# First attention layer: every context addition on GpSimd, the output norm through a PSUM bank by ScalarE and VectorE, other stages moved

### Which function is being tuned?

```python
h = relu(layernorm(x))
# layer 0, per batch: H = 4 heads, Dh = 64, Nc = 8 blocks of 256 keys
scores = einsum('bhnd,bhjcd->bhnjc', q, kc) / sqrt(Dh)
scores = where(mask == 0, -10.0, clip(scores, -10.0, 10.0))
attn = softmax(scores, axis=-1)            # over the 256 keys of a block
ctx = einsum('bhnjc,bhjcd->bhnd', attn, vc)
out = ctx @ Wo.T + bo + h
out = (out - mean(out)) * rsqrt(var(out) + 1e-5) * gamma + beta
x = x + out
# layer 1: h = relu(layernorm(x)); graph attention with 4 heads; x = x + elu(...)
```

### Which lines change?

All context additions go to GpSimd. The output norm is (o - mean) * rstd by ScalarE, two tiles a chunk, from SBUF into the bank `pj`; VectorE multiplies by gamma in the bank and adds the residual (x plus beta) from the bank back into `o`. It now runs in the fourth stretch of the first pair. The statistics of the next x move from the fourth to the second stretch, its ReLU from the second pair's first stretch to the first pair's third, and the ReLU that rebuilds the residual o to the second pair's third stretch. The ring of residual tiles has three buffers instead of two, and its loads and GpSimd's beta and bias additions are placed anew. After the last batch the same norm alternates between two banks.

```diff
@@ -58,7 +58,7 @@
     C_B = PAIRS * C_PR
     CHUNKS = B * C_B
     SLOTS = 6
-    RING = 2
+    RING = 3
     S_K, S_Q = 8 * 16, 4 * 16
     with ExitStack() as ctx_:
...
@@ -174,15 +176,9 @@
             pr, c = divmod(rest, C_PR)
             return b, pr, c
-        def on_pool(ch):
-            b, pr, c = place(ch)
-            return pr == 0 and c >= NCH
-
         def added(ch):
-            mine = on_pool(ch)
-            count = sum(1 for k in range(ch + 1) if k % NCH and on_pool(k) == mine)
-            return (ctx_pool if mine else ctx_dve), count
+            return ctx_added, ch + 1 - (ch // NCH + 1)
         def columns(ch):
             b, pr, c = place(ch)
@@ -203,6 +199,9 @@
         def j_v(b, first):
             return j_qk0(b, first) + G_QK
+
+        def tail_bank(k):
+            return pj[:] if k % 2 == 0 else sc[:, 0, :]
         @block.sync
         def _(sp):
@@ -245,22 +244,31 @@
                         sp.dma_start(dst[0:D, hd, cols], src[mine, cols]).then_inc(done, 16)
                         sp.dma_start(dst[D:P, hd, cols], src[mine, cols]).then_inc(done, 16)
-            def stack_behind(t0, halves):
+            def load_ring(b, k):
+
+                if b > 1 or k >= RING:
+                    sp.wait_ge(pair_done, G_WO * (b - 1) + k - RING + 1)
+                sp.dma_start(xr[:, k % RING, :, :], rows_of(x, b - 1)[:, 2 * k:2 * k + 2, :]).then_inc(xr_in[k % RING], 16)
+
+            def stack_behind(t0, halves, ring_of):
+
+                def load_pairs(first_k, end_k):
+                    if ring_of:
+                        for k in range(first_k, end_k):
+                            load_ring(ring_of, k)
                 sp.wait_ge(behind_free, halves + 1)
                 sp.wait_ge(scores_ready, t0 + 3 * NT)
                 stack_q(slice(0, 3 * IW), q_begun)
+                load_pairs(3, 4)
                 sp.wait_ge(scores_ready, t0 + 3 * NT + NT // 2)
                 stack_k(slice(0, N // 2), k_begun)
+                load_pairs(4, 6)
                 sp.wait_ge(scores_ready, t0 + 4 * NT)
                 stack_k(slice(N // 2, N), k_stacked)
+                load_pairs(6, 7)
                 stack_q(slice(3 * IW, N), q_stacked)
-
-            def load_ring(b, k):
-
-                if b > 1 or k >= RING:
-                    sp.wait_ge(pair_done, G_WO * (b - 1) + k - RING + 1)
-                sp.dma_start(xr[:, k % RING, :, :], rows_of(x, b - 1)[:, 2 * k:2 * k + 2, :]).then_inc(xr_in[k % RING], 16)
+                load_pairs(7, 8)
             def batch(b, first, nxt):
                 if first:
@@ -269,18 +277,18 @@
                     sp.wait_ge(behind_free, j_wo(b) - G_V - G_QK + 1)
                 sp.dma_start(h[:], rows_of(x, b + 1 if nxt else b)).then_inc(x_in, 16)
                 if not first:
-                    for k in range(G_WO):
+                    for k in range(RING):
                         load_ring(b, k)
-                    sp.wait_ge(out_ready, b)
-                    sp.dma_start(rows_of(x1, b - 1), o[:]).then_inc(x1_stored, 16)
-                stack_behind(2 * JC * b * C_PR, j_qk1(b, first) + G_QK)
+                stack_behind(2 * JC * b * C_PR, j_qk1(b, first) + G_QK, b)
                 if first:
                     sp.wait_ge(mask_built, 2 * NT)
                 else:
+                    sp.wait_ge(out_ready, b)
+                    sp.dma_start(rows_of(x1, b - 1), o[:]).then_inc(x1_stored, 16)
                     sp.wait_ge(x1_stored, 16 * b)
                 sp.dma_start(o[:], rows_of(x, b)).then_inc(o_in, 16)
                 if nxt:
-                    stack_behind(JC * (2 * b + 1) * C_PR, j_qk0(b, first) + G_QK)
+                    stack_behind(JC * (2 * b + 1) * C_PR, j_qk0(b, first) + G_QK, 0)
             sp.wait_ge(group_free, 4 + G_TR + G_QK)
             stack_k(slice(0, N // 2), k_begun)
@@ -322,7 +330,7 @@
                 pool.wait_ge(normed, ch + 3)
                 if ch % NCH > 1:
                     pool.wait_ge(*added(ch - 1))
-                nc.gpsimd.tensor_tensor(columns(ch), columns(ch), part[:, ch % 2, :], ALU.add).then_inc(ctx_pool, 1)
+                nc.gpsimd.tensor_tensor(columns(ch), columns(ch), part[:, ch % 2, :], ALU.add).then_inc(ctx_added, 1)
             def add_bias(b, k):
@@ -330,10 +338,15 @@
                 pool.wait_ge(o_ready, b * NT + 2 * k + 2)
                 nc.gpsimd.tensor_tensor(rows, rows, spread(bo_r[:], 2), ALU.add).then_inc(bias_added, 1)
+            def loads(b, k):
+
+                mine = len(range(k % RING, G_WO, RING))
+                return (b - 1) * mine + k // RING + 1
+
             def add_beta(b, k):
                 rows = xr[:, k % RING, :, :]
-                pool.wait_ge(xr_in[k % RING], 16 * ((b - 1) * (G_WO // RING) + k // RING + 1))
+                pool.wait_ge(xr_in[k % RING], 16 * loads(b, k))
                 nc.gpsimd.tensor_tensor(rows, rows, spread(beta_r[:], 2), ALU.add).then_inc(beta_added, 1)
             def add_beta_last(k):
@@ -344,17 +357,17 @@
             for ch in range(CHUNKS):
                 b, pr, c = place(ch)
-                if ch >= 4 and (ch - 4) % NCH and on_pool(ch - 4):
+                if ch >= 4 and (ch - 4) % NCH:
                     add_part(ch - 4)
                 add_tiles(ch)
-                if pr == 0 and b and 17 <= c < 17 + G_WO:
-                    add_beta(b, c - 17)
+                if b and 25 <= ch % C_B < 25 + G_WO:
+                    add_beta(b, ch % C_B - 25)
                 if pr == 1 and b == B - 1 and 8 <= c < 8 + G_WO:
                     add_beta_last(c - 8)
-                if pr == 1 and 24 <= c < 24 + G_WO:
-                    add_bias(b, c - 24)
+                if pr == 1 and 20 <= c < 20 + G_WO:
+                    add_bias(b, c - 20)
             for ch in range(CHUNKS - 4, CHUNKS):
-                if ch % NCH and on_pool(ch):
+                if ch % NCH:
                     add_part(ch)
         @block.scalar
@@ -369,6 +382,13 @@
                 nc.scalar.activation(o[:, t, :], o[:, t, :], ACT.Relu, bias=shift_r[:, t:t + 1],
                                      scale=rstd_r[:, t:t + 1]).then_inc(o_ready, 1)
+
+            def post(k, to):
+
+                for i in range(2):
+                    t = 2 * k + i
+                    nc.scalar.activation(to[:, i * F:(i + 1) * F], o[:, t, :], ACT.Identity, bias=shift_o[:, t:t + 1],
+                                         scale=rstd_o[:, t:t + 1]).then_inc(post_normed, 1)
             def high_half(g, pr, src):
@@ -423,20 +443,29 @@
                     high_half(k, 1 - pr, pj[:])
                 if pr == 0 and c == 10 and not first:
                     make_rstd(2 * b, rstd_o)
-                if pr == 1 and c == 1 and nxt:
+                if pr == 0 and c == 17 and nxt:
                     act.wait_ge(kept, b + 1)
                     make_rstd(2 * b + 1, rstd_x)
-                if pr == 1 and 3 <= c < 3 + NT // 2 and nxt:
-                    if c == 3:
+                if pr == 0 and 19 <= c < 25 and nxt:
+                    if c == 19:
                         act.wait_ge(shift_ready, b + 2)
-                    make_h(2 * (c - 3))
-                    make_h(2 * (c - 3) + 1)
-                if pr == 1 and 21 <= c < 21 + NT // 2:
-                    if c == 21:
+                    for t in range(3 * (c - 19), min(3 * (c - 18), NT)):
+                        make_h(t)
+                if pr == 0 and c // NCH == 3 and not first:
+                    k = c % NCH
+                    if k == 0:
+                        act.wait_ge(shift_o_ready, b)
+                        act.wait_ge(behind_free, j_qk1(b, first) + G_QK + 1)
+                    else:
+                        act.wait_ge(pair_done, G_WO * (b - 1) + k)
+                    post(k, pj[:])
+                if pr == 1 and c // NCH == 2:
+                    k = c % NCH
+                    if k == 0:
                         act.wait_ge(o_in, 16 * b + 16)
                         act.wait_ge(kept, b + 1)
-                    make_o(2 * (c - 21))
-                    make_o(2 * (c - 21) + 1)
+                    make_o(2 * k)
+                    make_o(2 * k + 1)
             def step(ch):
@@ -473,6 +502,13 @@
             for ch in range(CHUNKS + 3):
                 step(ch)
             make_rstd(2 * B - 1, rstd_o)
+            act.wait_ge(shift_o_ready, B)
+            for k in range(G_WO):
+                if k == 0:
+                    act.wait_ge(behind_free, j_wo(B - 1) + G_WO + G_QK + G_WO + 1)
+                if k >= 2:
+                    act.wait_ge(pair_done, G_WO * (B - 1) + k - 1)
+                post(k, tail_bank(k))
         @block.vector
         def _(dve):
@@ -536,13 +572,6 @@
                 to = columns(ch) if first else part[:, ch % 2, :]
                 nc.vector.tensor_tensor(to, num[:, ch % 2, :], part[:, ch % 2, :], ALU.mult).then_inc(normed, 1)
-            def add_part(ch):
-
-                dve.wait_ge(normed, ch + 3)
```

(123 more changed lines are left out.)

### Where does the old version spend its time?

One profiled execution on the slowest core, in us unless ns is written; L12 is line 12 of the kernel. 1 busy time (PEld: TensorE's weight loads), 2 busy tenths in 40 slices (PEclk: granted clock), 3 DMA queues, 4 the chain that ended last, 5 costly groups with the idle time before them and its releaser, 6 DMA issues. The chain is left out here.

```text
span 4574.4 us, 73645 instructions
## 1 busy us (share of the span) xinstructions
PE 4272.2 (93%) x29744; PEld 1518.9 (33%) x29744; DVE 3914.8 (86%) x4059; ACT 2505.4 (55%) x4210; POOL 1628.4 (36%) x829
## 2 busy tenths in 40 slices
PE   6999899799899899989989989589999999999999
PEld 3334234234234323323323422233333333333332
DVE  7789888888888888888978879678988989898898
ACT  6786586587587577578668658333232232322220
POOL 1655654655565565565565567100000000000000
PEclk9999999999999999999999999899999999999999
DMA  7101111021021021020120120221120202212011
GB/s 262 33 15 52 49 31 51 15 65 51 14 66 52 10 70 44 10 77 17 35 79 14 39 62 18 77 75 52 42 83 20 75 20 84 63 36 80 19 57 29
DMA packets 261363, 233.42 MB, mean 51 GB/s; under 512 B 141856, under 2 KB 230304, under 8 KB 254880
## 3 DMA queue, kind: packets, MB, share of 16 engines
q1 hardware_dynamic: 261024, 228.70, 17.3%
HBM read 140.31 MB, written 38.01 MB: 39 GB/s over the span
## 5 line engine op out<-in xcount | busy, mean ns | idle before, releaser
L317 POOL TENSOR_TENSOR a_both<-a_e 128x1024 f32<-128x1024 f32 x512 | 1220.4, 2384 | 1244.6 <-PE a_den L754 851.8
L383 ACT ACTIVATE a_e<-a_e 128x1024 f32<-128x1024 f32 x1024 | 1061.2, 1055 | 576.6 <-DVE a_e L524 562.0
L1258 DVE SCALAR_TENSOR_TENSOR b_p<-b_r,b_q,b_mask 128x2048 f32<-128x2048 f32 x512 | 1185.0, 2347 | 150.3 <-PE b_den L1450 140.8
L524 DVE SCALAR_TENSOR_TENSOR a_e<-a_sc,a_limit 128x1024 f32<-128x1024 f32 x1024 | 1200.6, 1214 | 21.4 <-PE a_sc L731 19.2
L1446 PE MATMUL b_num<-b_p,b_u 128*32 128x512 f32 x8192 | 979.4, 595 | 17.2 <-DVE b_p L1258 17.2
L744 PE MATMUL a_num<-a_e,a_v 128*32 128x512 f32 x8192 | 983.4, 597 | 8.5 <-DVE a_part L537 2.6
L730 PE MATMUL a_sc<-a_q_st,a_kh_st 128*128 128x512 f16 x2048 | 789.7, 386 | 163.5 <-DVE a_e L524 154.0
L731 PE MATMUL a_sc<-a_q_st,a_kl_st 128*128 128x512 f16 x2048 | 786.2, 384 | 0.0
L407 ACT ACTIVATE a_part<-a_den 64x512 f32<-64x512 f32 x1024 | 607.0, 593 | 20.2
L1450 PE MATMUL b_den<-b_p,b_g 128*32 128x512 f32 x4096 | 533.5, 592 | 0.0
L537 DVE TENSOR_TENSOR a_part<-a_num,a_part 128x512 f32<-128x512 f32 x448 | 307.6, 687 | 238.1 <-ACT a_part L407 236.6
(11 more groups left out here) (131 smaller groups left out, 3258.8 us busy)
## 6 DMA issues: line engine op xcount, KB each, us to landing
b_r<-s_rows SPq DMA_DIRECT2D x32, 1024.0 KB, 6.7
a_kh_st<-a_k_hi SPq DMA_DIRECT2D x128, 128.0 KB, 2.3
a_kl_st<-a_k_lo SPq DMA_DIRECT2D x128, 128.0 KB, 2.3
a_h<-x SPq DMA_DIRECT2D x8, 2048.0 KB, 8.8
a_o<-x SPq DMA_DIRECT2D x8, 2048.0 KB, 8.8
b_hv<-x SPq DMA_DIRECT2D x32, 512.0 KB, 6.1
b_xr<-x SPq DMA_DIRECT2D x32, 512.0 KB, 4.1
out<-b_xr SPq DMA_DIRECT2D x32, 512.0 KB, 3.8
```

Of the source, the lines that this page charges most:

```text
L317: nc.gpsimd.tensor_tensor(both[:, ch % 2, :, :], e[:, s, :, :], e[:, s + 1, :, :], ALU.add).then_inc(both_ready, 1)
L383: nc.scalar.activation(tile, tile, ACT.Exp, scale=float(D) ** -0.5).then_inc(p_ready, 1)
L524: nc.vector.scalar_tensor_tensor(e[:, slot(at), :, :], sc[:, 2 * (jt % 2):2 * (jt % 2) + 2, :], -EDGE, spread(limit[:, jt % NT, ib * IW:(i ...
L1258: nc.vector.scalar_tensor_tensor(p[:, jt % PB, :], r[:, n, :], q[:, n, jt:jt + 1], mask[:, jt, :], ALU.max, ALU.mult).then_inc(p_ready, 1)
```

### How long did it take before?

| what | value |
|---|---|
| time, median of 3 (lowest, highest) | 4574.65 us (4574.14, 4574.97) |
| the profiled execution's own time; span of its trace | 4576.32 us; 4574.4 us |
| busy: PE, DVE, ACT, POOL | 4272.2 us (93%), 3914.8 us (86%), 2505.4 us (55%), 1628.4 us (36%) |
| context additions, 128x512: on DVE (line 544), on POOL (line 325) | 280 of 1352 ns, 168 of 1340 ns |
| granted TensorE clock, mean | 0.987 |

### What was predicted before the run?

TensorE was taken to bound stretches with a projection behind the attention, VectorE's work and waits the others. Terms 7 + 18 + 1 - 1 - 17 gave 8 us a batch, 56 over seven: 4518 us, 8 in 10 between 4465 and 4572.

### What happened to the run time?

The edit saved 1.8% of the run time.

The changed kernel takes 4491.78 us (median of 4; 4490.87 to 4493.89) against 4574.54 us of the kernel before timed beside it: a ratio of 0.982, 95% interval 0.9806 to 0.9834. That is 82.8 us less.

What follows compares the result with a forecast made beforehand.

Steps and rivals of the forecast that it cites:

- the second stretch: First pair's second stretch: centring makes way for statistics, 5.2 us a chunk falls to 4.4, 7 us saved a batch.
- 1 us back for ScalarE: Third stretch: three rows of the next x a chunk on ScalarE take back 1 us of the saving.
- What bounds the stretches: Where a projection runs behind the attention TensorE never idles, so what VectorE sheds there mostly waits behind TensorE.
- The third stretch: Without two finishing steps (2.87 of 8.2 us a chunk) VectorE needs 5.3, TensorE's 5.9 rules: 18 us saved.
- The fourth stretch: VectorE waits for ScalarE and works from the bank: about 6.5 us a chunk for 4.4, 17 us lost.
- The wait for ScalarE: Fourth stretch, each chunk: two ScalarE activations of about 0.54 us instead of one make VectorE's 1.03 us wait 1.4.
- the two operations from the bank: Fourth stretch, each chunk: two VectorE operations at the normalising one's 0.69 us take 1.4 us more.
- The other stretches: First stretch and second pair: what VectorE sheds mostly waits behind TensorE, 1 us saved a batch.
- The sum: Batch loop: 7 + 18 + 1 - 1 - 17 = 8 us saved a batch, 56 us over seven batches.
- The way to a slower result that it named: Fourth stretch at 8 us a chunk from bank exchange and late ring loads: 29 us lost, 4602 us; slower 0.08.

### Why was the prediction right in direction and 26 us off?

The forecast was 4518 us, between 4465 and 4572; the kernel took 4491.8 us, 82.8 us less than before. Its account by stretches holds in the main; the second stretch was mis-sized and one step, 1 us back for ScalarE, did not come about.

**The main cause, as measured.** The norm on VectorE left the second and third stretch of the first pair, which gave 9.7 and 19.0 us a batch, and in its new form it cost only 17.4 us in the fourth. In the old form it cost 30 us there, and nothing was gained. The new form is cheap since its VectorE operations, with one operand in PSUM, are not held up by GpSimd.

**What bounds the stretches: right.** It said that what VectorE sheds next to a projection waits behind TensorE. In the stretch of the output projection VectorE's busy time fell from 43.11 to 33.51 us and the stretch stayed at 47.8 us, with TensorE busy in all of it. Moving only the context additions to GpSimd took 354 us from VectorE's busy time and gave 17.8 us.

**The third stretch, forecast 18 us less, then 1 us back for ScalarE's rows of the next x: 19.0 us less measured.** It went from 65.8 to 46.8 us a batch, as TensorE became the limit. This is the largest term: over the seven batches that have an output norm it is some 130 us. The step of 1 us back failed. ScalarE was busy 40.22 of 46.80 us, and VectorE's wait for it grew from 1.10 to 1.84 us in every other chunk, but TensorE was busy throughout, so the wait cost nothing.

**The second stretch, forecast 7 us less: 9.7 us measured (45.5 to 35.8).** This is the term that was most off. The prediction read 5.2 us a chunk before and 4.4 after. The 5.2 came from 41.80 us of one batch taken for 8 chunks; they held about 7.5. That batch was also 2 us shorter than the others, as one pair of centring steps was not held up in it. The mean before is 5.7 us a chunk; after, 4.5.

**The fourth stretch, forecast 17 us more: 17.4 us measured (34.8 to 52.1).** The wait for ScalarE was put at 1.4 us and was 1.27 to 1.47 in nearly every chunk, and the two operations from the bank were put at 1.4 us and took 1.4. That the wait costs this much was tested: with VectorE's half one chunk later and the same work, the stretch took 42.3 us and the kernel 4423.3 us. More than half of what the fourth stretch lost is a wait for an order of steps, not work.

**The other stretches: 1 us forecast, 0.7 measured.** The sum was 8 us a batch and came to 12.0; times seven batches 56 us against 84.8 in the trace, of which 2.9 lie in the first batch, which the sum left out, and 9.9 in the last.

**What the prediction did not ask: why the old norm was so dear.** It took the 2.87 us of two finishing steps (times rstd, plus residual; two tiles) as given. Two rival explanations of the gain were that the place helped (a stretch without a projection) or that the form did (from the bank, and not from SBUF to SBUF). With the old form at the new place, and all else as changed, the kernel took 4584.4 us, 0.17% slower than before: 19 us a batch were gained in the third stretch and 10 in the second, and 30 lost in the fourth, 65.0 us against 34.8. So the new places alone give nothing, and the form at the new place gives some 90 us (4584.4 against 4491.8). No run has the new form at the old place. The form is cheap mainly because it does not meet GpSimd: at their lengths alone, the old four VectorE operations of a chunk would take 1.9 us and the new two take 1.4, so only 0.5 us a chunk is less work, while in the loop the old ones took some 4.8 us. A VectorE operation on two SBUF tensors of 128x256 takes 0.48 us alone and 1.48 us in the loop of before; beside a 2.36 us and a 1.44 us GpSimd addition a pair of them took 3.98 us and ended 0.28 us behind the second. With GpSimd's beta and context additions around the third stretch left out, and VectorE's work untouched, the pair fell from 2.87 to 1.86 us, the stretch from 65.8 to 58.9 us and the kernel to 4497.0 us. The operations on the bank took 0.69 to 0.70 us each, on twice as many elements, in every chunk and in the tail alike; VectorE's context additions of the kernel before, as large but from two SBUF tensors, took 0.68 to 2.49 us.

The Trainium skill, SBUF — State Buffer, section "Who interferes with whom", has it that a VectorE instruction with two SBUF inputs contends with a GpSimd instruction that reads SBUF, that the one that issues first holds the shared ports for the whole of its instruction, and that one with at most one SBUF input, outside the two-port modes, doesn't contend. These traces agree in all three: 3.98 us for the pair that began 0.06 us after GpSimd's; 0.87 us for the pair that began 0.7 us ahead of it; 0.69 us from the bank at all times.

**The way to a slower result that it named**, late loads of the three-buffer ring that would bring the fourth stretch to 8 us a chunk, did not come about: a chunk took 6.5 us, and none of GpSimd's 56 additions to a residual tile waited for its load.

### What carries over to other kernels?

When a VectorE operation has one duration in the tail and another in the loop, look at what GpSimd does beside it: moving the job elsewhere in a loop that GpSimd fills did not help here (0.17% slower), and giving one operand a place in PSUM did. Judge what an engine sheds stretch by stretch, by whether TensorE idles there: here 516 us less of VectorE's busy time gave 83 us. And where two engines hand a bank to each other within one step of a pipeline, put the second half one step later: here that took the kernel on from 4491.8 to 4423.3 us.

### What was not expected of the hardware?

- Whether a pair of centring steps took 0.87 or 2.98 us hung on 0.3 us of start: 0.41 or 0.72 us ahead of GpSimd's addition it took 0.87, 0.12 us ahead of it 2.98, as GpSimd's operation then got in between the two steps and the second took 2.59 us. Taking another VectorE operation from before them saved 2.1 us in most batches in this way, beside the operation's own 0.6.
- The hold goes both ways: GpSimd's addition of two key tiles, 2.38 us in the median of 512, took 2.58 us when it began 0.12 us behind the centring steps and 2.69 when 0.41.
- Two dependent VectorE operations with a semaphore between them start 0.81 us apart (1243.53 and 1244.34) at 0.70 us each, where independent ones overlap by some 0.1 us (1213.84 and 1214.44, 0.60 us apart at 0.69).
